# An attention and LSTM kernel: the first stage in another order round its DMA transposes

### What does this kernel compute?

```python
x = x + linear_attention(word_image_attention(x, cond, mask))   # first stage
x = x + fp4_ffn(lstm(x, h0=cond))                               # second stage

# word_image_attention, per sequence
q, k, v = split(x @ c_attn_w + c_attn_b)
k = concat([img @ uk_w.T + uk_b, k]); v = concat([img @ uv_w.T + uv_b, v])
scores = q @ k.T / sqrt(16)
scores = where(kj <= qi + 1, scores, -10000.0) + mask
out = (softmax(scores) @ v) @ c_proj_w + c_proj_b

# linear_attention, per sequence and head
q, k, v = relu(x @ Wq.T + bq), relu(x @ Wk.T + bk), x @ Wv.T + bv
out = (q @ (k.T @ v)) / max(q @ k.sum(), 1e-6)
out = layernorm(out + x) * gamma + beta
```

### What does the change do?

The order of the turn changes on every engine. TensorE begins it with q and k of t1; the second half of the scores, for t2, and the whole p product, for t3, follow a turn later than before; v of t1 comes in two halves; q of the linear attention moves to the next turn. The two qkT transposes and the two pT transposes are issued one after the other, ahead of the loads. x, the image values and the rows of x for the residual are loaded for two tiles at once. ScalarE makes the second copy of the high parts of q and k from the first, in place of VectorE's casts from PSUM. The mask is made ready for all tiles in one operation. The low part of x1 is made by VectorE, not GpSimd. Scores use banks 0 and 1 alone, bank 2 only holds q and k.

```diff
-    mask_in = sb("mask_in", [P, NT, S])
-    add_mask = sb("add_mask", [P, KEYS])
+    o_img = sb("o_img", [P, 2, H, HD + 1])
+    add_mask = sb("add_mask", [P, NT, KEYS])
     prob = sb("prob", [P, H, KEYS])
     row_max = sb("row_max", [P, H])
     p16 = sb("p16", [P, H, 2, S], F16)
@@ -291,9 +291,9 @@
     rstd = sb("rstd", [P, 1])
     z_rows = sb("z_rows", [P, D])
     zg_rows = sb("zg_rows", [P, D])
...
 
+    def x_of(t):
+
+        return x_in[:, :, P * t.parity:P * t.parity + P]
...
+    def x_part(t, part):
+
+        return xT16[:, t.parity, part, :].rearrange("p (c r) -> p c r", c=C)
...
-
-                    sp.wait_ge(s["xT_lo"], t1.count())
-                    sp.dma_start(x_in[:, :, :], x_cols_tiles[t1.number() + 1]).then_inc(x_loaded, 16)
...
-                hold(sp, s["qk_split"], t1.count(2, 2), "sp_passed")
+
+                hold(sp, s["qk_again"], t1.count(), "sp_passed")
+                hold(sp, s["qk_split"], t1.count(), "sp_passed")
                 hold(sp, s["scores_ps"], t1.count(2, 2, back=1), "sp_passed")
                 for b in range(2):
                     r = slice(64 * b, 64 * b + 64)
                     sp.dma_start_transpose(qkT[:, b, :, 0:S], qk16[r].rearrange("p h s d -> p (h s d)")).then_inc(qkT_in, 16)
             if t2:
+                probs_turn(t2, 0)
                 probs_turn(t2, 1)
...
-            if t3:
-                after(sp, s["xb_ready"], t3.count(back=1))
-                sp.dma_start(x_res[:, :], x_tiles[t3.number()]).then_inc(xres_loaded, 16)
...
+                if t1.parity == 0:
+                    hold(sp, s["img_part"], t1.count(2, 2, back=1), "sp_passed")
...
             if t5:
-                sp.wait_ge(s["x1_ready"], t5.count())
-                sp.dma_start(x1_tiles[t5.number()], x1_rows[:, :]).then_inc(s["x1_stored"], 16)
                 hold(sp, s["x1_lo"], t5.count(), "sp_passed")
                 sp.dma_start_transpose(x1T_all[:, :, :, bass.ds(t5.number() * 2, 2), :].rearrange("p i c b s -> p (i c) (b s)"),
...
+                sp.dma_start(x1_tiles[t5.number()], x1_rows[:, t5.parity, :]).then_inc(x1_stored[t5.parity], 16)
+            if t1 and t1.parity == 0 and (t1.loop is not None or t1.b < NT - 2):
+
+                sp.wait_ge(s["xT_lo"], t1.count(2))
+                sp.dma_start(x_in[:, :, :], x_cols_pairs[t1.pair() + 1]).then_inc(x_loaded, 16)
+            if t3 and t3.parity == 0:
+                after(sp, s["xb_ready"], t3.count(back=1))
+                sp.dma_start(x_res[:, :, :], x_pairs[t3.pair()]).then_inc(xres_loaded, 16)
...
-        def qkv(t):
+        def qk(t):
...
-            after(pe, s["masked"], t.count(2, 2, back=1))
+            after(pe, s["qk_again"], t.count(back=1))
+            after(pe, s["qk_split"], t.count(back=1))
...
+        def v_twice(t, h):
+
+            if h == 0:
+                after(pe, s["v_lo"], t.count(back=1))
+                row = bias_bf["attn"][:, None, 2 * D:3 * D].to_broadcast([96, 2, D])
...
         def scores(t, e):
 
             if e == 0:
                 hold(pe, qkT_in, t.count(per=32, nth=32), "pe_passed")
                 hold(pe, s["kimg_in"], t.count(), "pe_passed")
-            else:
-                hold(pe, s["v_lo"], t.count(), "pe_passed")
+            hold(pe, s["masked"], t.count(e, 2), "pe_passed")
...
         def step(tiles):
             t1, t2, t3, t4, t5 = tiles
+            if t1:
+                qk(t1)
+            if t4:
+                linear_q(t4)
+            if t2:
+                scores(t2, 1)
+            if t3:
+                attend(t3, 0)
+                attend(t3, 1)
             if t4:
                 linear_kv(t4)
             if t1:
-                qkv(t1)
+                v_twice(t1, 0)
             if t4:
                 outer(t4)
-                ffn_transpose(t4, "outer")
             if t3:
                 if t2:
-                    pe.wait_ge(s["masked"], t2.count(1, 2))
+                    pe.wait_ge(s["masked"], t2.count(2, 2))
                 rows_transpose(t3, bank[0], o_rows[:, :, :].rearrange("p h d -> p (h d)"), "o_norm", "onT_ps")
-            ffn_transpose(t4, "heads")
+            ffn_transpose(t4, "outer")
+            if t1:
...
+            for place in ("heads", "ctx"):
+                ffn_transpose(t4, place)
             if t3:
                 after(pe, s["kv_masked"], t3.count(back=1))
                 project(t3)
-            if t2:
-                attend(t2, 0)
+            if t1:
+                scores(t1, 0)
             if t3:
                 rows_transpose(t3, bank[6][:, D:2 * D], y_rows, "y_sb", "yT_ps")
-            if t1:
-                scores(t1, 0)
-            if t2:
-                attend(t2, 1)
-            if t1:
-                scores(t1, 1)
+            ffn_transpose(t4, "mean")
...
-            if t3:
-                linear_q(t3)
...
+            act.wait_ge(x_loaded, t.pair_count())
+            after(act, s["qkv_ps"], t.count(back=2))
+            act.copy(x_part(t, 0), x_of(t)).then_inc(s["xT_hi"], 1)
...
+            if t1 and (t1.loop is not None or t1.b < NT - 1):
+                x_hi(Tile(t1.loop, t1.b + 1))
+            if t1:
+                act.wait_ge(s["qk_ps"], t1.count())
+                after(act, qkT_in, t1.count(per=32, nth=32, back=1))
+                act.copy(qk16[:, :, 0, :], bank[2].rearrange("p (h d) -> p h d", d=HD)).then_inc(s["qk_hi"], 1)
+                act.wait_ge(s["qk_hi"], t1.count())
+                act.copy(qk16[:, 0:H, 1, :], qk16[:, 0:H, 0, :])
+                act.copy(qk16[:, H:, 2, :], qk16[:, H:, 0, :]).then_inc(s["qk_again"], 1)
...
                 probs_hi(t2, 1)
             if t1:
                 act.wait_ge(s["qkv_ps"], t1.count())
...
-            if t1 and (t1.loop is not None or t1.b < NT - 1):
-                x_hi(Tile(t1.loop, t1.b + 1))
...
-                                         add_mask[:, None, :].to_broadcast([P, 4, KEYS]), ALU.add)
+                                         bank[side][:, 0:4 * KEYS].rearrange("p (r k) -> p r k", k=KEYS),
+                                         add_mask[:, bass.ds(t.number(), 1), :].to_broadcast([P, 4, KEYS]), ALU.add)
...
+            if t2:
+                maxima(t2, 0)
+            if t1 and (t1.loop is not None or t1.b < NT - 1):
+                x_lo(Tile(t1.loop, t1.b + 1))
...
+            if t1:
+
+                dve.wait_ge(s["qk_hi"], t1.count())
+                heads = bank[2].rearrange("p (h d) -> p h d", d=HD)
+                dve.tensor_tensor(qk16[:, 0:H, 2, :], heads[:, 0:H, :], qk16[:, 0:H, 0, :], ALU.subtract)
+                dve.tensor_tensor(qk16[:, H:, 1, :], heads[:, H:, :], qk16[:, H:, 0, :], ALU.subtract)\
+                    .then_inc(s["qk_split"], 1)
+            chore(t1, 0)
+            if t2:
+                masked(t2, 1)
+                maxima(t2, 1)
+            if t3:
+
...
-            chore(t1, 0)
-            if t1:
-
-                dve.wait_ge(s["qk_hi"], t1.count())
-                heads = bank[2].rearrange("p (h d) -> p h d", d=HD)
-                for h0, lo_at, hi_at in ((0, 2, 1), (H, 1, 2)):
-                    r = slice(h0, h0 + H)
-                    dve.tensor_tensor(qk16[:, r, lo_at, :], heads[:, r, :], qk16[:, r, 0, :], ALU.subtract)
-                    dve.tensor_copy(qk16[:, r, hi_at, :], heads[:, r, :]).then_inc(s["qk_split"], 1)
...
+            if t1:
+                if t1.loop is None and t1.b == 0:
+
+                    dve.wait_ge(mask_loaded, 16 * 2)
+                    dve.scalar_tensor_tensor(out=add_mask[:, :, 0:S], in0=add_mask[:, :, 0:S], scalar=SCORE,
+                                             in1=causal[:, None, 0:S].to_broadcast([P, NT, S]), op0=ALU.mult, op1=ALU.add)\
+                        .then_inc(s["mask_ready"], 1)
+                masked(t1, 0)
...
-            for e in range(2):
-                if t1:
-                    masked(t1, e)
-                    maxima(t1, e)
```

More of the change, by code:

```diff
@@ L208, in program @@
     by_bank = lambda t: t.rearrange("p (e h) d -> p e h d", e=2)
-    x_tiles = x.rearrange("b s d -> (b s) d").rearrange("(n p) d -> n p d", p=P)
-    x_cols_tiles = x_columns.rearrange("(c p) (n r) -> n p c r", p=P, r=P)
+    x_cols_pairs = x_columns.rearrange("(c p) (n r) -> n p c r", p=P, r=2 * P)
+    x_pairs = x.rearrange("b s d -> (b s) d").rearrange("(n j p) d -> n p j d", j=2, p=P)
     mask_sides = mask.rearrange("(n e) u v s -> e n (u v s)", e=2)
@@ L219, in program @@
     vimg_dram = nc.dram_tensor("image_values", (B, H * (HD + 1)), F32, kind="Internal").ap()
+    vimg_sides = vimg_dram.rearrange("(n e) c -> e n c", e=2)
     ident = sb("ident", [P, P])
@@ L258, in program @@
     bq_sb = sb("bq_sb", [P, C])
-    x_in = sb("x_in", [P, C, P])
-    xT16 = sb("xT16", [P, 2, D], F16)
+    x_in = sb("x_in", [P, C, 2 * P])
+    xT16 = sb("xT16", [P, 2, 2, D], F16)
     qk16 = sb("qk16", [P, 2 * H, 4, HD], F16)
@@ L293, in program @@
     zg_rows = sb("zg_rows", [P, D])
```

(160 more changed lines are left out.)

38 lines of the change are left out of this document (3 added, 35 removed).

### Where does the old version spend its time?

How to read it: one execution, slowest core, us unless ns; L and a number is a source line. 1 busy time by engine, 2 the same in 40 slices (tenths; PEclk the granted TensorE clock), 3 DMA queues, 4 the chain that set the end, 5 groups by cost and what they waited for, 6 DMA issues and landing times.

```text
span 1082.9 us, 23122 instructions
## 1 busy us (share of the span) xinstructions
PE 843.2 (78%) x7750; PEld 523.7 (48%) x7750; DVE 753.4 (70%) x1899; ACT 406.0 (37%) x1017; POOL 395.6 (37%) x532
## 2 busy tenths in 40 slices
PE   3156776867768768778776689999999999999985
PEld 1124444544444444445444355566665555665643
DVE  5276887666666666666655358888888888888884
ACT  1142434434434344344343333333333333333331
POOL 0063767556556566565564201111111111111111
PEclk8667878778888887787787799999999999999997
DMA  4835456464454554554552100000000000000000
GB/s 110 235 60 102 82 111 101 92 122 93 103 117 92 107 116 88 112 105 95 117 97 61 30 1 12 20 21 20 21 20 21 20 21 20 21 20 21 20 21 24
DMA packets 197872, 72.28 MB, mean 67 GB/s; under 512 B 164657, under 2 KB 196785, under 8 KB 197812
## 3 DMA queue, kind: packets, MB, share of 16 engines
q1 hardware_dynamic: 197812, 71.46, 31.2%
HBM read 25.19 MB, written 8.47 MB: 31 GB/s over the span
## 4 chain that ended last, share of the span: by engine, by line
PE 39%; DVE 10%; SPq 10%; issue 9%; DMA 9%; POOL 6%; ACT 5%; DVEq 0%; POOLq 0%; ACTq 0%
PE bank L755 12%; DMA pT<-p 8%; SPq L559 7%; PE bank L898 7%; PE bank L887 6%; PE bank L979 6%; DVE hqT L1499 3%; POOL p L635 2%; PE bank L971 2%; ACT hqT L1176 2%; SPq L529 2%; PE bank L808 2%; DVE h_value L170 1%; PE bank L760 1%; PE bank L794 1%
## 5 line engine op out<-in xcount | busy, mean ns | idle before, releaser
L707 POOL TENSOR_TENSOR ffn_room<-h_value,h_scale 128x704 f32<-128x704 f32 x32 | 44.4, 1387 | 292.0 <-DVE h_value L171 292.0
L755 PE MATMUL bank<-gu,xqT 128*128 128x512 f16 (+1 forms) x576 | 129.7, 365 | 0.7 <-DVE xqT L1514 0.7
L628 POOL TENSOR_TENSOR prob<-prob,row_max 128x520 f32<-128x520 f32 x64 | 69.6, 1088 | 111.4 <-DVE row_max L1322 111.4
L898 PE MATMUL bank<-wh,h 128*64 128x512 f16 x768 | 100.2, 385 | 3.5 <-ACT h L1151 2.1
L887 PE MATMUL bank<-wx,x1T 128*64 128x512 f16 x768 | 96.2, 387 | 6.3 <-DMA x1T<-x_split 6.3
L635 POOL TENSOR_TENSOR p<-prob,p 128x512 f16<-128x512 f32 x64 | 75.3, 1177 | 64.9 <-ACT p L1063 64.6
L887 PEld LDWEIGHTS bank<-wx,x1T 128*64 128x64 f16 x768 | 78.7, 201 | 18.9 <-DMA x1T<-x_split 6.8
L979 PE MATMUL bank<-dn,hqT 128*128 128x256 f16 x576 | 71.9, 281 | 19.6 <-DVE hqT L1499 19.6
L794 PE MATMUL bank<-qkT 64*64 64x65 f16 x1024 | 26.4, 238 | 74.0 <-DMA qkT<-qk 74.0
L1314 DVE TENSOR_TENSOR prob<-bank,add_mask 128x260 f32<-128x260 f32 x128 | 48.7, 422 | 50.6 <-PE bank L794 35.5
L1363 DVE TENSOR_TENSOR qk<-bank,qk 128x256 f16<-128x256 f32 x64 | 26.8, 418 | 80.3 <-ACT qk L1100 80.3
(11 more groups left out here) (191 smaller groups left out, 1948.5 us busy)
## 6 DMA issues: line engine op xcount, KB each, us to landing
vimg_in<-image_values SPq DMA_DIRECT2D x64, 68.0 KB, 2.6
x_in<-in_x_columns SPq DMA_DIRECT2D x32, 128.0 KB, 2.3
x_res<-in_x SPq DMA_DIRECT2D x32, 128.0 KB, 2.3
x_rows<-x_rows_sb SPq DMA_DIRECT2D x32, 128.0 KB, 2.0
ffn_room<-x_rows SPq DMA_DIRECT2D x64, 64.0 KB, 2.2
out<-ffn_room SPq DMA_DIRECT2D x64, 64.0 KB, 2.0
mask_in<-in_mask_Bx1x1xS_ff SPq DMA_DIRECT2D x2, 512.0 KB, 6.3
x1T<-in_L_cond_Wx SPq DMA_DIRECT2D x1, 1024.0 KB, 6.8
```

The lines of the kernel that those rows point to most:

```text
L628: pool.tensor_tensor(prob[:, r, :], prob[:, r, :], row_max[:, r, None].to_broadcast([P, 8, KEYS]), ALU.subtract).then_inc(s["shifted"], 1)
L755: last = pe.matmul(dst, lhs(a, c), rhs(b, c), start=first and c == 0 and a == b, stop=c == C - 1 and (a, b) == parts3[-1], skip_group_chec ...
L898: last = pe.matmul(bank[e][B * h:B * h + B, :], h16[:, m, c, :], half_cols(wh16, a, c, h), start=False, stop=True, skip_group_check=True)
```

### How fast was the old version?

| | |
|---|---|
| time, median of 3 (lowest to highest) | 1083.73 us (1080.93 to 1084.64) |
| profiled execution, and its span | 1084.63 us, 1082.9 us |
| busy: TensorE, VectorE, ScalarE, GpSimd | 78%, 70%, 37%, 37% of the span |
| mean granted TensorE clock | 0.869 |
| share of 16 DMA engines, queue 1 | 31.2% |
| first stage, from 300 to 400 us: TensorE, VectorE, ScalarE, GpSimd | 74.83, 62.31, 40.93, 59.45 us busy |
| the same stretch: granted clock, DMA share | 0.81, 0.51 |
| TensorE's other waits from 300 to 400 us, six turns | for pT 4.0 us, for kv_bd 3.9 us |
| between the scores (to 323.63 us) and the next q and k product (from 328.24) | products of 1.46 us (q) and 2.77 us (k and v) for the linear attention |
| chain that ended last, largest shares | TensorE 39%, VectorE 10%, DMA queue's issue 10%, no wait seen 9%, DMA 9% |

### What happened to the run time?

| | before | after |
|---|---|---|
| time, median (lowest to highest) | 1083.05 us (1080.93 to 1084.64, 4 runs) | 1032.64 us (1030.74 to 1034.22, 4 runs) |
| span of the profiled execution | 1082.9 us | 1029.0 us |
| busy: TensorE, VectorE, ScalarE, GpSimd | 78, 70, 37, 37% | 79, 72, 41, 36% |
| mean granted TensorE clock | 0.869 | 0.905 |

What follows compares the result with a forecast made beforehand. A loop of latencies, with no engine full, was taken to bound the first stage's turn of 16.7 us or more; savings of 2.8 to 3.3 us in some 20 turns and about 1.5 in ten, 75 in all, gave 1,010 us, range 980 to 1,048.

Steps and rivals of the forecast that it cites:

- The loop of latencies through the transposes: First stage: split of q and k, its two transposes, then the scores close the turn; new order hides the transposes' 6.1 us.
- pT is off the path: First stage: the p product waits a turn, so TensorE's pT wait, 4.0 us in 100 us, leaves the path.
- The late load of x: Queue's last load, behind x1_lo's wait, holds ScalarE, split and transposes: turn 17.2 us, kernel 1,100 us; slower given 0.07.
- 12.4 us busy: TensorE's busy time in one first-stage turn after the change, before waits are added.
- The waits that stay: TensorE's remaining waits in a first-stage turn, y_rows above all, estimated at 1.0 to 1.5 us.
- 13.4 to 13.9 us: First-stage turn after the change, 12.4 us busy plus remaining waits; 2.8 to 3.3 us less in some 20 even turns.
- The first ten turns: First-stage turns that carry weight rounding; about 1.5 us less in each.
- VectorE's two casts of the high parts of q and k: First stage: VectorE sheds two casts of 0.42 us, which ScalarE takes on.
- The second stage stays: From 600 us on, where TensorE is busy 435 us of 480, no change in time.
- The 75 us of the sum: Total first-stage saving, from some 20 even turns and the ten first ones.

### Why was the prediction right in direction and where its sum was off?

The main cause of the measured 50 us, by which the kernel fell from 1083.0 to 1032.6 us, is that the DMA transposes of q and k closed the loop of every turn before and lie under TensorE's other work now. Leaving out one of the two made the old order 69.9 us faster (1082.9 to 1013.0), and the new order, with its x load moved forward, only 3.2 (991.8 to 988.6). Before, the wait was paid twice: TensorE stood 1.14 us for y_rows and then 1.66 us for qkT, and ran the products behind at a granted clock of 0.50. One of them, k and v of the linear attention, stands in the loop itself; it took 1.76 to 2.77 us in the turns between 200 and 500 us and takes 1.46 in all of them now. How much of the gain is the wait and how much the clock was not measured apart.

A second effect takes 41 us of the gain back: the load of x for two tiles comes too late for ScalarE in every second turn. Issued early, the same load gives 991.8 us.

Point by point:

- The loop of latencies through the transposes, and that the new order hides it: right, shown by the two pairs of times above. One link of the loop was read from the wrong engine. The prediction has the transposes follow the split of q and k (the making of their low parts, done at 315.01). They followed the first transposition of the probabilities in SyncE's queue, issued until 315.20; it waits for ScalarE's and GpSimd's work on the probabilities, and ScalarE comes to that only behind the k and v product of the linear attention. Both ways stand behind the same 4.2 us of products, so the sum did not suffer.
- "pT is off the path": right, the wait for it, 12.3 us between 200 and 500 us before, is no longer among TensorE's waits. With only the queue's order changed in the old kernel, and the p product where it was, TensorE waited 5 us a turn for pT and the kernel took 1111.3 us.
- The late load of x was named only as the way to a slower kernel, with a turn of 17.2 us throughout. It does happen, but in every second turn: one of 17.36 us, beside 11.74 for the next. The prediction treated it as a case that comes or doesn't, and left it out of its sum. This is the step that failed. It costs 1.6 us a turn: the steady turns take 14.3 us on average, and 12.75 with the load early.
- Its cause was given as the queue waiting for the low part of x1. That part is done at 301.64; the load goes out at 306.39 because the queue first issues the pT transposes (to 301.98), the image values (1.52 us), the x1 transposition (1.22) and the store (0.44). With the load ahead of the last three, the kernel took 993.7 us.
- TensorE's turn was put at 12.4 us busy. That term was 1.8 us too large: the undisturbed turn has 9.9 us at a granted clock of 1.00, and with the load early TensorE is busy for 166.7 us of 200, or 10.6 us of a 12.75 us turn. The sum carried over 12.4 us from a stretch with a clock of 0.81, and put what the clock gives back at nothing.
- The waits that stay, put at 1.0 to 1.5 us, were too small: with the load early TensorE is idle for 2.1 us of a turn. The one for y_rows was sized well (18.5 us in 200, or 1.2 a turn); those for qkT (5.8), for the image's column of qkT (4.3) and for o_rows (3.3) come on top.
- With these two terms put right, 13.4 to 13.9 us become 12.7, which is the turn with the load early. The late load adds its 1.6. That the turn of 14.3 came out near the forecast, a saving of 2.1 us against 2.8 to 3.3, is in part luck: the busy term was off one way, the waits and the load the other.
- The first ten turns were to save 1.5 us each. They saved 0.3, and 1.4 with the x load early (154.7 us instead of 168.9 for the ten). So the mechanism was right there and the late load took the gain.
- VectorE's two casts of the high parts of q and k were counted as a relief. Moved to ScalarE in the kernel before, they changed nothing (1082.7 us), since the queue issued qkT behind pT whether the split ended at 315.01 or at 314.52.
- The second stage stays: nearly so, 514.5 and 511.6 us from the last tile's scores to the end.

The range, 980 to 1,048 us, held the time; the forecast of 1,010 was 23 us too low. The 75 us of the sum compare with 50.4 measured, and with 91.0 once the load is early. The change's loads for two tiles, its mask and its low part of x1 were not run alone, so how the gain divides among the parts of the change stays open.

The Trainium skill's page "DMA: Bandwidth & Descriptors" has in its section "Rules for kernel authors" the advice to issue a DMA early, compute, and wait late. This case's traces agree: the same load made ScalarE wait 5.0 us each time when issued last in the queue (at 306.39 for a cast wanted near 303.6), and not at all when issued right behind the qkT transposes.

### What carries over to other kernels?

- In a software pipeline that a DMA closes, put everything that doesn't need it between its issue and its consumer. To see whether it closes the turn, leave half of it out: the old order lost 6.5% of its time, the new one 0.3%. The difference holds what the clock gives back too, so it is no price of the transfer alone.
- An issuing queue is an engine with an order of its own. When its transposes are grouped, look at what stands last in it and who begins the next turn with that: here one plain load of 0.40 us of issue, behind some 6 us of others, of which the last 3.2 were the ones that mattered, cost 41 us, because an engine that works in order had put its consumer first.
- Look at neighbouring turns by themselves. A mean of 14.3 us was made of 17.4 and 11.7. And when stalls go, take busy times from a stretch at the clock that the engine will then have.

### What did the runs show of the hardware?

- A stall of TensorE was paid twice here. In the changed kernel, after 4.14 us of idling that end at 312.98, the same products take 1.24, 1.49, 1.18 and 1.28 us (outer product, second half of v, linear attention out, projection); in the next turn, without the stall, 0.72, 0.85, 0.68 and 0.82. From 312.98 to 318.60 us the granted clock was 0.52, next to the lower of its two levels, 1.2 GHz; the scores at 318.63 run in 0.32 us again. The long turn has a clock of 0.80, the short one of 1.00. The Trainium skill's page "TensorE: Matmul & The Clock Gate", section "HAM oscillation — how this bites in real kernels", describes such a kernel, in which waits for DMA between groups of matmuls throw each group back to the half clock; the trace agrees, with 12.0 against 9.9 us for one turn's work.
- Shorter stalls did the same in the kernel before. TensorE was busy for 1.88 of the 4.60 us up to 304.60, its longest wait was 1.66 us, and from 304.67 to 311.30 the granted clock was 0.50; from 311.30 to 317.60 it was 1.00.
- A DMA transposition holds the issuing queue for long: about 1.6 us for each of the two of qkT (3.2 for both) and 1.2 for x1T, against 0.40 for a plain load of 256 KB in the changed kernel. All transposes of a turn take about 7.3 us of issue, in a turn of 12.75 us with the x load early.
- The same load of x took 0.40 us to issue and 2.9 to land at the end of the queue, and 0.96 and 3.6 us right behind the two qkT transposes.
- Doubling a load from 128 to 256 KB moved its landing only from 2.2 us to 2.9.
